# Fourth layer's attention: the order of the small steps on GpSimd and VectorE inside a chunk

**Profile.** The page is one execution under the profiler, slowest core; times in us unless marked ns, Lnnn a source line. Parts: engine busy times, 40 slices in busy tenths (PEclk is TensorE's granted clock), DMA queues, the critical chain, the costliest instruction groups (busy, mean ns, idle before and its releaser), DMA issues. The chain is left out here.

```text
span 1194.2 us, 23090 instructions
## 1 busy us (share of the span) xinstructions
PE 861.8 (72%) x7398; PEld 671.7 (56%) x7398; DVE 734.1 (61%) x1668; ACT 635.3 (53%) x1946; POOL 543.0 (45%) x583
## 2 busy tenths in 40 slices
PE   4778877994999999982006660789999999996107
PEld 2556555772666666661004540677877877885106
DVE  5899973774577777765840004556666666564666
ACT  4899984772787777861003121655555455552201
POOL 4788871565122222221027883656555555552010
PEclk9999997996799999995557785699999999998558
DMA  8600000000000000004003337000000000000102
GB/s 264 167 1 0 0 2 1 1 1 0 1 2 1 0 0 0 1 2 140 3 27 60 53 45 155 1 2 1 1 1 0 0 0 0 0 1 21 50 5 73
DMA packets 44511, 32.30 MB, mean 27 GB/s; under 512 B 3102, under 2 KB 41278, under 8 KB 44454
## 3 DMA queue, kind: packets, MB, share of 16 engines
q1 hardware_dynamic: 38567, 27.13, 8.0%
q0 software_dynamic: 5888, 4.46, 2.8%
HBM read 18.57 MB, written 12.88 MB: 26 GB/s over the span
## 5 line engine op out<-in xcount | busy, mean ns | idle before, releaser
L983 ACT ACTIVATE arena<-ps,arena 128x256 f32<-128x256 f32 x256 | 117.7, 472 | 30.2 <-DVE arena L1486 16.0
L1981 PEld LDWEIGHTS ps<-arena 128*128 128x128 f32 x1024 | 120.8, 192 | 14.7 <-issue 11.5
L1981 PE MATMUL ps<-arena 128*128 128x128 f32 x1024 | 127.9, 278 | 0.3 <-POOL arena L667 0.3
L1956 PE MATMUL ps<-arena,wdn 128*128 128x256 f32 x512 | 123.2, 384 | 2.5 <-ACT arena L983 2.5
L911 ACT ACTIVATE arena<-ps,arena 128x256 f32<-128x256 f32 x256 | 117.9, 482 | 4.4 <-DVE arena L1293 3.5
L565 POOL TENSOR_TENSOR rrs<-rve,work 128x1 f32<-128x1 f32 x64 | 35.1, 549 | 154.8 <-DVE rve L1253 154.8
L1956 PEld LDWEIGHTS ps<-arena,wdn 128*128 128x128 f32 x512 | 94.8, 193 | 14.0 <-issue 3.0
L1293 DVE TENSOR_REDUCE arena<-ps 128x4 f32<-128x1024 f32 x64 | 78.1, 1222 | 19.5 <-PE ps L1814 19.2
L1486 DVE TENSOR_REDUCE arena<-ps 128x4 f32<-128x1024 f32 x64 | 77.7, 1215 | 18.8 <-PE ps L1956 18.8
L974 ACT ACTIVATE wdn<-ps 128x512 f32<-128x512 f32 x64 | 38.2, 598 | 91.0 <-PE ps L1981 90.8
L667 POOL TENSOR_TENSOR arena<-wpost,arena 128x512 f32<-128x512 f32 x64 | 66.5, 1039 | 28.9 <-DVE arena L1478 28.9
(11 more groups left out here) (302 smaller groups left out, 2200.6 us busy)
## 6 DMA issues: line engine op xcount, KB each, us to landing
rows_d<-big SPq DMA_DIRECT2D x2, 2048.0 KB, 8.7
big<-sums_d SPq DMA_DIRECT2D x8, 512.0 KB, 7.3
big<-in_x SPq DMA_DIRECT2D x4, 512.0 KB, 9.2
sums_d<-wdn SPq DMA_DIRECT2D x1, 2048.0 KB, 10.7
sums_d<-tt SPq DMA_DIRECT2D x1, 2048.0 KB, 15.5
out<-wdn SPq DMA_DIRECT2D x8, 256.0 KB, 2.1
arena<-in_wup SPq DMA_DIRECT2D x8, 170.5 KB, 2.3
wdn<-in_wdn SPq DMA_DIRECT2D x1, 1360.0 KB
```

What stands on the lines that cost most here:

```text
L983: act.activation(p3[:, u, h, :], ps[:, 2 * u + h // 2, (h % 2) * HW:(h % 2 + 1) * HW], ACT.Exp, bias=mx3[:, u, h:h + 1], accum_out=sm3[:, ...
L1956: ins = pe.matmul(ps[:, 2 * u + t // 2, (t % 2) * HW:(t % 2 + 1) * HW], qx3[:, bu, 4 * c4 + t, :, :].rearrange("p h q -> p (h q)"), qk3[:, ...
L1981: pe.matmul(ps[:, 4 + kt, t * P:(t + 1) * P], p3[:, pc % 2, t, kt * P:kt * P + P], mix3[:, pc % 2, t, :], start=True, stop=True).then_inc( ...
```

**Old kernel.**

- time, median of three runs: 1192.55 us
- profiled execution, own time: 1196.49 us
- its span in the profile: 1194.2 us
- TensorE matmuls busy over the span: 861.8 us (72%)
- VectorE / ScalarE / GpSimd busy over the span: 734.1 / 635.3 / 543.0 us
- from 850 to 900 us: TensorE busy: 46.69 of 50 us, granted clock 1.00
- from 850 to 900 us: VectorE / ScalarE / GpSimd busy: 30.47 / 25.90 / 29.17 us

**Reference program.**

```python
def _L3_attn_ref(x, Wq, Wkv, Wo, bo, Wpre, Wpost):
    q = x @ Wq.T
    kv = x @ Wkv.T
    k, v = jnp.split(kv, 2, axis=-1)
    q, k, v = (to_heads(q), to_heads(k), to_heads(v))      # 8 heads of 16
    q = q * cos + rotate_half(q) * sin
    k = k * cos + rotate_half(k) * sin
    dots = jnp.einsum('bhid,bhjd->bhij', q, k) * scale
    dots = jnp.einsum('bhij,gh->bgij', dots, Wpre)
    attn = jax.nn.softmax(dots, axis=-1)
    attn = jnp.einsum('bhij,gh->bgij', attn, Wpost)
    out = jnp.einsum('bhij,bhjd->bhid', attn, v)
    return out.transpose(0, 2, 1, 3).reshape(b, n, H * DH) @ Wo.T + bo

t = t + _L3_attn_ref(_ln_t(t), ...)        # 16 images of 256 tokens, 128 channels
t = t + _L3_ffn_ref(_ln_t(t), ...)         # gates = _ln_t(t) @ gate_w
```

**Patch.** On GpSimd the copy for the next image moves from behind two multiplications to the front of its step, and the row's power and its keeping move to the end of the step. On VectorE the reciprocals of the chunk before come behind the maximum of the current chunk (and behind the rotary products, where there are any). The statistics of a row tile come one step later than its sum, ahead of the copy out of PSUM, and its normalisation one step later than before, as the last instruction of a step. TensorE and ScalarE have the instructions and the order of before.

```diff
@@ GpSimd, l3_step @@
                 cur, prev = at[:2]
-                row_rs(1, row_tile(at[9]))
-                row_keep(1, row_tile(at[10]))
+                if cur is not None and cur[1] % 4 == 0:
+                    b = 2 * cur[0] + cur[1] // 4
+                    if not isinstance(b, int) or b + 1 < B:
+                        l3_h(b + 1, 1 - cur[1] // 4)
                 if prev is not None:
...
                         l3_qx(b, s // 4, s % 4 + 2)
-                    if s % 4 == 0 and more:
-                        l3_h(b + 1, 1 - s // 4)
                     if s % 4 == 2 and more:
                         l3_rope(b + 1, 1 - s // 4)
                     if s % 4 >= 2 and more:
                         l3_qx(b + 1, 1 - s // 4, s % 4 - 2)
+                row_rs(1, row_tile(at[9]))
+                row_keep(1, row_tile(at[10]))
@@ VectorE, l3_step @@
-                if prev is not None:
-                    m, u = 8 * prev[0] + prev[1], prev[1] % 2
-                    dve.wait_ge(l3["exp"], L2_END["exp"] + 4 * m + 4)
-                    dve.reciprocal(rc3[:, u, :], sm3[:, u, :]).then_inc(l3["rc"], 1)
                 if cur is not None:
...
                                       ALU.max, negate=True).then_inc(l3["mx"], 1)
+                if prev is not None:
+                    m, u = 8 * prev[0] + prev[1], prev[1] % 2
+                    dve.wait_ge(l3["exp"], L2_END["exp"] + 4 * m + 4)
+                    dve.reciprocal(rc3[:, u, :], sm3[:, u, :]).then_inc(l3["rc"], 1)
                 row_logits(1, row_tile(at[11]))
+                if row_tile(at[9]) is not None:
+                    row_stats(1, row_tile(at[9]), l3["t4"])
                 if prev2 is not None:
...
                     row_total(tile8, ps[:, 7, 0:C], tt, l3["t4"])
-                    row_stats(1, tile8, l3["t4"])
-                row_norm(1, row_tile(at[9]))
+                row_norm(1, row_tile(at[10]))
```

**Forecast.** TensorE was taken to bound the fourth layer's attention, busy 46.69 of 50 us, so only shortening its gaps counts. The copy's -9.6 us and the end's +2.5 us sum to -7.1 us, or 1185.5 us, between 1180.5 and 1191.

**Effect.** The kernel now needs 0.59% less time.

| | before | changed |
|---|---|---|
| time, median | 1193.74 us of 4 runs (1192.41 to 1195.89) | 1187.18 us of 4 runs (1185.79 to 1187.29) |
| ratio | | 0.9941, 95% interval 0.9921 to 0.9960 |
| profiled execution, own time / span | 1196.49 / 1194.2 us | 1185.79 / 1183.5 us |
| TensorE / VectorE / ScalarE / GpSimd busy | 861.8 / 734.1 / 635.3 / 543.0 us | 858.2 / 726.9 / 635.6 / 542.4 us |

The account below looks back on a forecast made before the run.

Parts of the forecast that it names:

- the reciprocals' place: VectorE's loop: reciprocals come up to 4 us later, but the mixing matrix is used a step on; no new wait expected.
- The copy's gain: TensorE's gap ahead of q and k: falls from 1.05 to 0.41 us, 0.64 us for each of 15 images, together 9.6 us.
- The wait named: Ahead of q and k, once the copy is early: TensorE still waits for VectorE's read of the logits, 0.41 us.
- the earlier maximum: VectorE's reordering: maximum starts a few tenths earlier, gives little, as exponentials already end well before TensorE needs them.
- The cost at the end: Stage's end: next tile's statistics stand behind the logits' read, 1.86 us exposed once, plus tenths at transpositions; about 2.5 us.
- The danger named: Strongest way to the other side: late reciprocals hold up the mixing matrix about 1 us per image; chance of slower 0.08.
- The 1197 us given for this case: Kernel time if late reciprocals eat the copy's gain and the end's cost remains; chance of slower 0.08.

Follow-up runs that it names:

- the spread: Statistics and normalisation each one step later on VectorE, power and keeping at the end of GpSimd's step, against the kernel before: 1200.61 us, ratio 1.0055.

**Why the prediction was right in its direction and sum, and wrong in three sizes.**

The forecast was 1185.5 us, 7.1 us less than the 1192.55 us known of the kernel before. Measured were 1187.18 us, 6.6 us less than the 1193.74 us measured beside it. The main cause of the gain is the one forecast: TensorE, which bounds this stage, waited 1.05 us once an image for GpSimd's copy of the next image's channels, and the copy depended on nothing late; it only stood behind two multiplications. With the copy moved to the front of GpSimd's step and nothing else changed, the stage took 348.80 us instead of 355.66, and the kernel 1188.92 us beside 1193.81. That the sum came so close is partly luck, as errors of its terms cancelled: for the copy 9.6 us were forecast and 6.9 us measured, for the reciprocals' place nothing and 3.6 us, for the end a cost of 2.5 us and 4.3 us. The measured terms make a gain of 6.2 us.

- **The copy's gain was mis-sized.** The step was: the gap ahead of q and k falls from 1.05 us to 0.41 us, the gap ahead of v, which waits for the same read of the logits; over 15 images 9.6 us. Measured was a gap of 0.66 us. With the copy alone moved, the loop, which has 13 of the 15 images, became 4.9 us shorter, and the start, which has the other two, 1.9 us. The wait named was the right one, but its size was taken from another instruction: in the changed kernel v starts 0.10 us after the read ends and q and k 0.34 us after it (850.90 to 851.24 us). In the program both check two more semaphores behind that read, so the number of checks is not the difference; where the 0.24 us come from is open. In the steady loop an image takes 20.2 us instead of 20.6.
- **The reciprocals' place was put at nothing.** The forecast said that the earlier maximum gives little, as the exponentials end well before TensorE needs them. It holds for the steady loop, where from the seventh image on the kernel with the copy alone moved and the one with copy and reciprocals moved both take 20.2 us an image. It fails in the start and the first images: there VectorE stood 2.00 us in front of the reciprocals for the chunk before's exponentials, with rotary products behind them that were ready, and the fourth scores waited 1.79 us for exponentials. With copy and reciprocals moved that wait was gone, the start took 33.55 us instead of 35.13 with the copy alone, and the loop 286.94 us instead of 288.99.
- **A gain of 2.2 us in the start is the clock's.** The traced execution of the change has a start of 31.37 us, 2.2 us less again. Its scores of the first chunk ran at full clock, 1.89 us for the eight matmuls instead of 3.62 us, and began 14.16 us behind the first transposition instead of 14.94; in the traces of the kernel before and of the four with only some of the moves they began at 14.94 or 14.95 us. The order of work up to there is the same in all of them, so this is not put down to the change, though one trace of each kernel can't exclude it.
- **The cost at the end was mis-sized.** The step was: the next tile's statistics stand behind the logits' read, 1.86 us exposed once, with some tenths more: 2.5 us. Measured were 4.3 us. The last tile's part was about right: from the last projection to the last read the way grew from 4.85 to 6.88 us, 2.0 us. The tenths for transpositions that wait for a normalisation were too few. The normalisation now stands behind the next tile's sum, and five transpositions wait 4.4 us in all where they waited 2.7 us. The last attention matmuls wait 0.60 us for VectorE's copy out of PSUM, behind the statistics (1071.34 us), where they had waited 0.34 us for the mixing. And TensorE's clock was 0.81 over the end instead of 0.88, so that the same 135 matmuls took 18.32 us instead of 17.78. With the statistics and the normalisation left in place the end took 24.70 us instead of 28.96 us.
- **The danger named was real, and it was the copy's place that averted it.** The forecast feared that later reciprocals hold up the mixing matrix by 1 us an image. In the changed kernel the mixing is late, yet it is used a step on, and from 800 to 1040 us TensorE doesn't wait for it; it did once in the start, for 0.6 us (764.84 us). But the same delay reaches whatever stands behind the mixing on GpSimd. With the reciprocals moved and the copy left behind the mixing the kernel took 1219.60 us: the gap ahead of q and k grew to 2.0 us, and the clock fell behind 8 of 14 of these gaps; in the loop the longer gaps made 12.4 us and the slower matmuls 13.5 us. The 1197 us given for this case do not follow from its own terms: 15 images by 1 us, less 9.6 us, plus 2.5 us make 1200.5 us.

So the three parts are not three gains. The copy's place gives 6.9 us of the stage alone; the reciprocals' place gives 3.6 us more once the copy is out of their way (348.80 to 345.19 us), and costs 24.7 us without that; the spread gives 1.5 us alone and nothing beside the copy, and takes about 4 us at the end.

The Trainium skill, "Perfetto Trace Analysis", section "Optimization Strategy", says to find the gaps of the engine that should be saturated, to see which semaphore each waits for, and to make that dependency start sooner. By that the copy was to be moved, and the trace agrees: its wait went from 13.7 us over 13 images to none. The Trainium skill, "TensorE: Matmul & The Clock Gate", section "Architectural detail: the array is 16× 32×32, not 1× 128×128", calls the queues of ScalarE, VectorE and GpSimd strictly first in, first out. The 2.00 us in which VectorE stood in front of the reciprocals with rotary products ready behind them agree with it.

**What to carry to other kernels.**

On an engine that isn't the bottleneck, look not at its busy share but at what stands in front of the one instruction that the bottleneck waits for; an instruction without late inputs goes first. When an instruction with a late input is moved back, follow everything behind it on the next engine too, and move both or neither. Work that is spread over steps to even out a loop pays at the loop's end, where the steps have nothing left to hide it: size the drain by its whole chain, tile by tile, and not by the last tile.

**What the runs showed of the hardware.**

With the reciprocals moved alone, TensorE had gaps of 1.85 to 2.2 us once an image, and its clock fell behind 8 of the 14 from the third image on. The granted clock was 0.83 over 860 to 870 us, and eight score matmuls behind the gap took 1.7 times as long (3.21 us instead of 1.89), which is 1.2 GHz for part of them. Behind the other 6 it stayed at 1.00. In the kernel before, with one gap of 1.78 us and then 1.25 us at most, the clock was 1.00 throughout the loop. A gap of 1 us more thus cost about 1 us at one image and 2.7 us at another; over the loop of 293.9 us the longer gaps made 12.4 us and the slower matmuls 13.5 us. The Trainium skill, "TensorE: Matmul & The Clock Gate", section "What's actually happening", has the clock at either 1.2 or 2.4 GHz, set by how busy the engine has recently been; the trace agrees with the two levels, as the stretch of 0.83 holds slow scores (3.21 us) and others at full speed (1.89 us).
